# Two-block macaron network: a partial expert tile on two column groups, and a shifted copy of the window features for GpSimd

## The diff under test

Experts: the high and low parts of the hidden rows hold only the two whole tiles (256 rows). The last 52 rows are multiplied in plain fp32, straight from `h` and from the loaded second weight `w2s`, in two halves of 128 output columns: one half goes to output rows 0 to 51, the other to rows 64 to 115 of `pY`. For that `h` has 16 slots instead of 4, and `w2s` two buffers, each loaded when the expert before last has ended. VectorE takes the last tile in two additions.

Window attention: VectorE takes 252 tokens instead of 248. A second copy of the features, `feat_off`, is written by VectorE beside the first, at another offset; GpSimd reads it in the steps where `cols.start % 4` is 0 or 1. To make room, `xn` lies in the memory of `wideT` (and is written one step later), and the softmax keeps its maxima and sums in the same columns of PSUM, half of the heads in each bank, so that two of its operations are done in two halves.

```diff
@@ moe_experts
-        w1s, w2s = ph.sb("w1s", [P, DK, F]), ph.sb("w2s", [P, FK, D])
-        NR = 4
+        w1s = ph.sb("w1s", [P, DK, F])
+        w2s = [ph.sb(f"w2s{p}", [P, FK, D]) for p in range(2)]
+        NR = 2 * FK
...
-        hTh, hTl = ([ph.sb(f"hT{n}{p}", [P, FK, HC], F32R) for p in range(2)] for n in "hl")
+        hTh, hTl = ([ph.sb(f"hT{n}{p}", [P, FK, FULL], F32R) for p in range(2)] for n in "hl")
...
-                    sp.wait_ge(w2_split, after(e - 1))
-                    sp.dma_start(w2s[:], w2[at(e), :, :].rearrange("a (k q) d -> q (a k) d", q=P)
-                                 ).then_inc(w2_loaded, 16)
+                    sp.wait_ge(y_in_psum, after(NJ * (e - 2) + NJ - 1))
+                    sp.dma_start(w2s[p][:], w2[at(e), :, :].rearrange("a (k q) d -> q (a k) d", q=P)
+                                 ).then_inc(w2_loaded[p], 16)
...
-                for j, (at_row, n) in enumerate(stationary):
+                for j in range(whole):
...
+                pe.wait_ge(y_ready, after(NJ * e + NJ - 3))
+                for f in range(FK):
+                    for side in range(2):
+                        last = nc.tensor.matmul(pY[side * HALF:side * HALF + REST, whole % 2, 0:P],
+                                                h[:, FK * p + f, FULL:C], w2s[p][:, f, side * P:(side + 1) * P],
+                                                start=(f == 0), stop=(f == FK - 1))
+                last.then_inc(y_in_psum, 1)
...
-                    split(hTh[p][:, f, 0:C], hTl[p][:, f, 0:C], h[:, f % NR, :], CUTS * e + 2 + f, h_split)
+                    split(hTh[p][:, f, :], hTl[p][:, f, :], h[:, FK * p + f, 0:FULL], CUTS * e + 2 + f, h_split)
@@ window_attention
-    DVE_TOKENS = 248
+    DVE_TOKENS = 252
...
+        SHIFT = DVE_TOKENS - 2
+        feat_off = [ph.sb(f"feat_off{p}", [P, NG, W + GW - SHIFT + 2]) for p in range(2)]
...
+                        cols = slice(st + 1 + DVE_TOKENS, st + 1 + GW)
+                        later = feat[p][:, :, cols] if cols.start % 4 >= 2 else (
+                            feat_off[p][:, :, cols.start - SHIFT:cols.stop - SHIFT])
                         nc.gpsimd.tensor_tensor(
-                            pair[st % RING][:, :, DVE_TOKENS:GW], feat[p][:, :, st + 1 + DVE_TOKENS:st + 1 + GW],
+                            pair[st % RING][:, :, DVE_TOKENS:GW], later,
                             feat[p][:, :, W + DVE_TOKENS:W + GW], ALU.subtract).then_inc(s["diff_pool"], 1)
...
-                nc.vector.tensor_copy(feat[p][:, m, W:W + GW], pA[:, m % 2, :]).then_inc(s["f_ready"], 1)
+                nc.vector.tensor_copy(feat[p][:, m, W:W + GW], pA[:, m % 2, :])
+                nc.vector.tensor_copy(feat_off[p][:, m, 0:W + GW - SHIFT], pA[:, m % 2, SHIFT - W:GW]
+                                      ).then_inc(s["f_ready"], 1)
...
-                    if main and st == KW + 3 and not (isinstance(g, int) and g == G - 1):
+                    if main and st == 2 * KW and not (isinstance(g, int) and g == G - 1):
+                        dve.wait_ge(s["o_in_psum"], after(GT * (g - 1) - 1))
                         normalise(g + 1)
...
-                            nc.vector.tensor_tensor(bond, bond, spread(spread(top, 1, NW), 3, KW), ALU.subtract
-                                                    ).then_inc(s["soft_step"], 1)
+                            for b in range(2):
+                                last = nc.vector.tensor_tensor(halves(bond)[:, :, b], halves(bond)[:, :, b], of_head(b),
+                                                               ALU.subtract)
+                            last.then_inc(s["soft_step"], 1)
```

More of the change, by code:

```diff
@@ L548, in moe_experts @@
     whole = C // P
-    HC = math.ceil(C / 32) * 32
-    stationary = [(at_row, math.ceil(n / 32) * 32) for at_row, n in tiles]
+    FULL = whole * P
+    REST = C - FULL
+    HALF = P // 2
+    assert NJ == whole + 1 and REST <= HALF
     with ExitStack() as memory:
         ph = Phase(nc, memory, tag)
-        w1s, w2s = ph.sb("w1s", [P, DK, F]), ph.sb("w2s", [P, FK, D])
-        NR = 4
+        w1s = ph.sb("w1s", [P, DK, F])
+        w2s = [ph.sb(f"w2s{p}", [P, FK, D]) for p in range(2)]
+        NR = 2 * FK
         h = ph.sb("h", [P, NR, C])
@@ L571, in moe_experts @@
         b1_loaded, b1_in_psum, b1_ready = ph.sem("b1_loaded"), ph.sem("b1_in_psum"), ph.sem("b1_ready")
-        w1_loaded, w2_loaded = ph.sem("w1_loaded"), ph.sem("w2_loaded")
-        b2_loaded, x_loaded = ph.sems("b2_loaded"), ph.sems("x_loaded")
+        w1_loaded = ph.sem("w1_loaded")
+        w2_loaded, b2_loaded, x_loaded = ph.sems("w2_loaded"), ph.sems("b2_loaded"), ph.sems("x_loaded")
         stored = ph.pool_dma_sems("stored")
@@ L576, in moe_experts @@
             ph.sem(n) for n in ("xT_in_psum", "xT_ready", "h_in_psum", "h_ready", "y_in_psum", "y_ready"))
-        padded = ph.sem("padded")
         high_cut, w1_split, w2_split, x_split, h_split = (
@@ L583, in _ @@
         def _(sp):
-            for s in (w1_loaded, w2_loaded, *b2_loaded):
+            for s in (w1_loaded, *w2_loaded, *b2_loaded):
                 sp.sem_inc(s, 16)
@@ L626, in _ @@
             pe.wait_ge(b1_ready, 1)
-            pe.wait_ge(padded, 4)
             def expert(i, p, last_of_all=False):
@@ L642, in expert @@
                 pe.wait_ge(w2_split, after(e))
-                for j, (at_row, n) in enumerate(stationary):
+                for j in range(whole):
                     pe.wait_ge(y_ready, after(NJ * e + max(j - 2, -1)))
-                    rows = slice(at_row, at_row + n)
+                    rows = slice(j * P, (j + 1) * P)
                     for f in range(FK):
@@ L648, in expert @@
                             pe.wait_ge(h_split, after(FK * e + f))
-                        last = split_matmul(nc, pY[0:n, j % 2, 0:D], (hTh[p][:, f, rows], hTl[p][:, f, rows]),
+                        last = split_matmul(nc, pY[:, j % 2, 0:D], (hTh[p][:, f, rows], hTl[p][:, f, rows]),
                                             (w2h[p][:, f, :], w2l[p][:, f, :]), f == 0, f == FK - 1)
                     last.then_inc(y_in_psum, 1)
+                pe.wait_ge(y_ready, after(NJ * e + NJ - 3))
[5 more added lines that the diff above has]
+                last.then_inc(y_in_psum, 1)
             expert(0, 0)
@@ L681, in expert @@
                     act.wait_ge(h_split, after(FK * e + f - NR))
-                    nc.scalar.activation(h[:, f % NR, :], pH[:, f % NH, 0:C], ACT.Gelu,
+                    if f == 0:
+                        act.wait_ge(y_in_psum, after(NJ * (e - 2) + NJ - 1))
+                    nc.scalar.activation(h[:, FK * p + f, :], pH[:, f % NH, 0:C], ACT.Gelu,
                                          bias=b1T[:, f, at(e)]).then_inc(h_ready, 1)
@@ L696, in _ @@
                 dve.sem_inc(s, LEAD)
-            for p in range(2):
-                for part in (hTh[p], hTl[p]):
-                    nc.vector.memset(part[:, :, C:HC].bitcast(F32), 0.0).then_inc(padded, 1)
             def split(high, low, whole, cut, done):
@@ L714, in split_x, with cut_w2 @@
                 cut_low(nc.vector, xTl[p][:], pX[:, :, 0:C], xTh[p][:]).then_inc(x_split, 1)
-            def cut_w2(e, p):
-                dve.wait_ge(w2_loaded, landed(e))
+            def cut_w2(e, i, p):
+                dve.wait_ge(w2_loaded[p], landed(i))
                 dve.wait_ge(y_in_psum, after(NJ * (e - 1) - 1))
-                cut_high(nc.vector, w2h[p][:], w2s[:]).then_inc(high_cut, 1)
+                cut_high(nc.vector, w2h[p][:], w2s[p][:]).then_inc(high_cut, 1)
             split_w1(0, 0)
             split_x(0, 0)
-            cut_w2(0, 0)
+            cut_w2(0, 0, 0)
             def take_y(i, p, j):
@@ L732, in take_y @@
                 dve.wait_ge(y_in_psum, after(NJ * e + j))
-                n = tiles[j][1]
-                nc.vector.tensor_tensor(yo[p][0:n, j, :], pY[0:n, j % 2, 0:D], b2s[p][0:n, :],
-                                        ALU.add).then_inc(y_ready, 1)
+                if j < whole:
+                    nc.vector.tensor_tensor(yo[p][:, j, :], pY[:, j % 2, 0:D], b2s[p][:], ALU.add).then_inc(y_ready, 1)
+                    return
+                for side in range(2):
+                    cols = slice(side * P, (side + 1) * P)
+                    last = nc.vector.tensor_tensor(yo[p][0:REST, j, cols], pY[side * HALF:side * HALF + REST, j % 2, 0:P],
+                                                   b2s[p][0:REST, cols], ALU.add)
+                last.then_inc(y_ready, 1)
             def expert(i, p, last_of_all=False):
@@ L750, in expert @@
                 if not last_of_all:
-                    cut_w2(e + 1, 1 - p)
+                    cut_w2(e + 1, i + p, 1 - p)
                 take_y(i, p, 1)
@@ L769, in low_w2 @@
                 pool.wait_ge(high_cut, after(CUTS * e + 1))
-                cut_low(nc.gpsimd, w2l[p][:], w2s[:], w2h[p][:]).then_inc(w2_split, 1)
```

(42 more changed lines are left out.)

## What the kernel has to compute

```python
# experts: E = 32, D = 256, F = 1024, C = ceil(4096 * 2 / 32 * 1.2) = 308 rows for each expert
he = jax.nn.gelu(jnp.einsum('ecd,edf->ecf', xe, w1) + b1[:, None, :], approximate=False)
ye = jnp.einsum('ecf,efd->ecd', he, w2) + b2[:, None, :]
...
# window attention: 16 heads, BD = 16, window of delta = 64 tokens
strain = disp_win - disp[:, :, :, None, :]
fused = strain @ strain_fused_w.T + strain_fused_b
bond_feats, damage_feats = (fused[..., :BD], fused[..., BD:])
bond_logits = (gelu(bond_feats + pos_feat) @ bond_out_w.T)[..., 0]
damage = jax.nn.sigmoid((gelu(damage_feats) @ damage_out_w.T)[..., 0] + damage_out_b)
logits = bond_logits - damage * 10.0
weights = jax.nn.softmax(jnp.where(cmask, logits, -jnp.inf), axis=-1)
out = jnp.einsum('bhtw,bhtwd->bhtd', weights, val_win)
```

## Where the time went without the edit

| | before |
|---|---|
| median of 3 runs | 3549.67 us (3546.0 to 3551.44) |
| profiled execution, its own time | 3549.0 us |
| its span | 3547.4 us |
| TensorE busy in the span | 2873.8 us (81%) |
| VectorE busy | 2606.2 us (73%) |
| GpSimd busy | 1839.5 us (52%) |
| ScalarE busy | 1708.7 us (48%) |

### Its profile

How to read it: one execution, slowest core, us unless ns; L and a number is a source line. 1 busy time by engine, 2 the same in 40 slices (tenths; PEclk the granted TensorE clock), 3 DMA queues, 4 the chain that set the end, 5 groups by cost and what they waited for, 6 DMA issues and landing times. The chain is left out here.

```text
span 3547.4 us, 62031 instructions
## 1 busy us (share of the span) xinstructions
PE 2873.8 (81%) x21631; PEld 2089.3 (59%) x21631; DVE 2606.2 (73%) x4773; ACT 1708.7 (48%) x1742; POOL 1839.5 (52%) x1061
## 2 busy tenths in 40 slices
PE   4399999769889499999858976687877878776599
PEld 4399999746666399999737941132322323222398
DVE  7477777567777477777676656788887888888565
ACT  1132333223222133333232239899899998997022
POOL 4433333333332333333371049999999999997100
PEclk9999999979899699999958989899998999999799
DMA  5354555311110255445341000032130321313300
GB/s 205 127 175 169 173 166 177 115 40 31 37 39 22 101 170 173 169 165 178 115 113 35 0 31 1 7 72 48 37 72 8 72 53 32 72 24 75 77 24 24
DMA packets 241199, 303.77 MB, mean 86 GB/s; under 512 B 99012, under 2 KB 203752, under 8 KB 234984
## 3 DMA queue, kind: packets, MB, share of 16 engines
q1 hardware_dynamic: 214972, 246.06, 23.2%
q0 software_dynamic: 19456, 53.77, 4.4%
q10 hardware_dynamic: 6576, 1.37, 0.2%
HBM read 224.57 MB, written 72.37 MB: 84 GB/s over the span
## 5 line engine op out<-in xcount | busy, mean ns | idle before, releaser
L2231 POOL TENSOR_TENSOR window_pair<-window_feat 128x1056 f32<-128x1056 f32 x512 | 1117.8, 2232 | 45.5 <-PE window_pW L2098 32.9
L2186 ACT ACTIVATE window_pair<-window_pair,tables_offset 128x2048 f32<-128x2048 f32 x512 | 997.1, 1997 | 41.6 <-POOL window_pair L2231 21.9
L2098 PE MATMUL window_pW<-window_pair,tables_reduce 128*32 128x512 f32 x4096 | 567.6, 637 | 191.1 <-ACT window_pair L2186 176.5
L2291 DVE TENSOR_TENSOR window_pair<-window_feat,window_pB 128x992 f32<-128x992 f32 x512 | 600.4, 1181 | 61.7 <-PE window_pW L2098 60.5
L73 POOL TENSOR_TENSOR moe_experts_w2l<-moe_experts_w2s,moe_experts_w2h 128x2048 fp32r<-128x2048 f32 x64 | 295.3, 4613 | 608.3 <-DVE moe_experts_w2h L68 608.3
L682 ACT ACTIVATE moe_experts_h<-moe_experts_pH,moe_experts_b1T 128x308 f32<-128x308 f32 x512 | 257.0, 518 | 445.6 <-PE moe_experts_pH L82 416.9
L80 PE MATMUL moe_experts_pY<-moe_experts_w2h,moe_experts_hTh 128*128 128x256 f32 (+1 forms) x1536 | 440.9, 287 | 25.5 <-DVE moe_experts_yo L734 25.3
L82 PE MATMUL moe_experts_pY<-moe_experts_w2h,moe_experts_hTl 128*128 128x256 f32 (+1 forms) x1536 | 431.4, 281 | 0.0
L81 PE MATMUL moe_experts_pY<-moe_experts_w2l,moe_experts_hTh 128*128 128x256 f32 (+1 forms) x1536 | 431.1, 281 | 0.0
L68 DVE CAST moe_experts_hTh<-moe_experts_h 128x308 fp32r<-128x308 f32 x512 | 199.7, 390 | 242.9 <-ACT moe_experts_h L682 242.9
L2098 PEld LDWEIGHTS window_pW<-window_pair,tables_reduce 128*32 128x32 f32 x4096 | 90.5, 111 | 414.8 <-ACT window_pair L2186 278.1
(11 more groups left out here) (343 smaller groups left out, 5627.3 us busy)
## 6 DMA issues: line engine op xcount, KB each, us to landing
moe_experts_w1s<-in_L_ffn_w_dram SPq DMA_DIRECT2D x64, 1024.0 KB, 4.9
moe_experts_w2s<-in_L_ffn_w_dram SPq DMA_DIRECT2D x64, 1024.0 KB, 5.5
window_wide<-window_band SPq DMA_DIRECT2D x64, 512.0 KB, 6.2
moe_experts_xr<-xe SPq DMA_DIRECT2D x64, 256.0 KB
ye<-moe_experts_yo POOLq DMA_DIRECT2D x64, 256.0 KB, 5.4
window_band<-window_prob SPq DMA_DIRECT2D x32, 512.0 KB, 4.9
xe<-moe_route_zeros SPq DMA_DIRECT2D x9, 1024.0 KB, 16.2
moe_experts_b2s<-in_L_ffn_b_dram SPq DMA_DIRECT2D x64, 128.0 KB, 5.2
```

The costliest lines, as they stand in the source:

```text
L2098: last = nc.tensor.matmul(pW[q * FT:(q + 1) * FT, b, :], wt["reduce"][:, k].rearrange("p two h k -> p (two h k)"), pair[st % RING][:, q, : ...
L2186: nc.scalar.activation(pair[st % RING][:], pair[st % RING][:], ACT.Gelu, bias=wt["offset"][:, st:st + 1]).then_inc(s["gelu_ready"], 1)
L2231: nc.gpsimd.tensor_tensor(pair[st % RING][:, :, DVE_TOKENS:GW], feat[p][:, :, st + 1 + DVE_TOKENS:st + 1 + GW], feat[p][:, :, W + DVE_TOKE ...
L2291: nc.vector.tensor_tensor(pair[st % RING][:, :, 0:DVE_TOKENS].rearrange("p (b q) t -> p b q t", q=HALF), feat[p][:, :, st + 1:st + 1 + DVE ...
```

## A guess before measuring

The prediction took TensorE to bound the experts, and GpSimd, then ScalarE, the window stage. It took 77 us (experts) and 41 us (window stage) from 3549.7, about 3432 us, 8 times in 10 between 3385 and 3485 us.

## Timing with the edit

Change in run time: -1.7%.

The kernel after takes 3488.01 us (median of 4, 3482.45 to 3493.01) against 3550.48 us before: a ratio of 0.9825, interval 0.9813 to 0.9837. That is 62 us less where 118 were forecast, just outside the range.

The account below looks back on a forecast made before the run.

Parts of the forecast that it names:

- The partial tile on two column groups: Experts, TensorE: the partial tile's 2.85 us become some 2.0 us as eight overlapping pairs, 0.85 us for each of 64 experts.
- Most of the 0.49 us should go: Experts: VectorE cuts 256 columns instead of 308, so TensorE's wait before the partial tile shrinks by 0.35 us an expert.
- GpSimd's two kinds of steps: Window stage: subtractions cost 2.4 or 2.0 us; the second copy leaves only the fast kind, 1.97 us with four tokens fewer.
- ScalarE bounds, VectorE comes close behind: Window stage after the change: ScalarE at 2.08 us a step, taken as 2.14 for VectorE; 0.08 us over 512 steps, 41 us.
- The rival, that the column pairs might not overlap: Experts: sixteen products in a row take 4.2 us, 86 us lost, total about 3615 us; slower given 0.05.

## Looking back

### Why the prediction was wrong

**The partial tile on two column groups: the cost was right, the path was wrong.** The forecast was 2.0 us for the tile in place of 2.85; it takes 1.89 us. But all of that was counted as time of the expert, on the ground that TensorE had no other gap than a wait of 0.49 us for VectorE. This is the step that failed. The wait was a sign that TensorE alone did not set the pace, and it took up what was saved on the tile. With the short tile but VectorE's cut put back to its old 308 columns, the kernel took 3527.8 us, the experts ended 4.4 us later than before the change, and TensorE waited 1.18 us in each expert. (The last tile's two additions, which come with the change, make VectorE's work in an expert 0.18 us longer; they are in that run too.)

**What sets the expert after the change is a loop of VectorE and GpSimd.** GpSimd makes the low part of the second weight in 4.60 us. VectorE's first cast of the hidden rows falls into that time and is held until its end (2.07 us instead of 0.28). Then VectorE has 11.44 us of work before it releases GpSimd again: 16.2 us in all. With GpSimd's part halved, the kernel took 3449.9 us, 38 us less, no cast took more than 0.43 us, and TensorE's wait went to 0 and 0.29 us in turn. With 0.47 us more work for TensorE in each expert it took 3488.2 us, no more than without. Before the change this loop set only every second expert (16.58 us). In the others (16.93 us) the cast was not held, and the path led through TensorE's tile to ScalarE and back to VectorE; there a shorter tile could count, but only for the 0.35 us between the two as long as VectorE's work stayed what it was.

**"Most of the 0.49 us should go": it grew to 0.69.** The narrower cut did save VectorE time, and that is what the experts gained from: with the wide cut put back the kernel loses 40 us, since VectorE's work between GpSimd's two subtractions grows from 11.44 to 12.07 us. With the narrow cut and TensorE's tile at its old length it takes 3503.4 us, 15 us more than after the whole change, and the experts end 17.8 us earlier than before the change. So of the 35 us that the experts gave (77 were forecast) about 18 need only the narrower cut, and 17 the shorter tile as well; the short tile with the wide cut gives none.

**GpSimd's two kinds of steps: right, but not the pace of the stage.** The forecast read 2.4 and 2.0 us from the trace and expected the second copy to leave 1.97; it left 2.02 and 2.03. The failed step is that GpSimd set the pace in all 512 steps, at 2.22 us each, so that 0.08 us could be taken off each. (The 135 instructions in 300 us from which the 2.22 us came include 2 small copies; whole groups with a softmax beside them took 2.28 us a step.) Only the first of eight groups, with no softmax beside it, ran at GpSimd's pace: it fell from 138.9 to 126.6 us. The six groups behind it fell by 12.9 us together, 0.03 us a step; GpSimd's busy time in 300 us of them fell from 289.16 to 262.74 us, but its waits in the groups with softmax grew from 32 to 99 us. Undoing the copy costs 13 us, where GpSimd as the pace of all steps would have made it 82 (0.16 us over 512 steps). So the window stage gave 22 us where 41 were forecast.

**"ScalarE bounds, VectorE comes close behind": half right.** In the groups with softmax ScalarE loses time waiting for transposes that come behind VectorE's work, 45.9 us in 900; before the change it was 33.7, with 16.2 us more for GpSimd, of which 5.0 are left. With the softmax's maximum and subtraction taken from VectorE the kernel took 3472.1 us, 16 us less, and the wait for the transposes fell to 30.7 us. The rest was not isolated: a loss at the start of each group is one candidate that no run here tests.

**The rival, that the column pairs might not overlap, did not come about.** The main cause of the gain is thus 35 us in the experts from a shorter VectorE chain, half of them only together with the shorter tile, and 22 us in the window stage, about half of them in the one group that GpSimd did bound. (These are from one profiled execution, which gained 57 us; the medians differ by 62.) The main cause of the missing 56 us is that neither TensorE's work in the experts nor GpSimd's in most of the window stage set the pace by itself, as was assumed for all 64 experts and all 512 steps.

On the held cast, the Trainium skill, "SBUF — State Buffer", section "Terms", says that VectorE and GpSimd share a pair of ports which one instruction holds from its start to its end, while the other is fully blocked. The trace agrees: the cast of 2.07 us starts 2.69 us into GpSimd's subtraction and ends 0.16 us behind it.

### What to carry to other kernels

A short wait of the busiest engine, repeated in every turn of a loop, need not be a small loss beside a bound: it can mean that another loop is the bound. Follow the waited-for engine round until it comes back to itself, and count its work; where that loop is the longer one, a saving on the engine that waits is worth nothing until it is shorter. Likewise an engine that is busy 96% of a stretch need not set its pace: look for a stretch in which its neighbours have less to do, and compare the time of a step there.

### What the runs showed of the hardware

GpSimd's subtraction of two operands from SBUF depends on where the first one starts: with the same 1040 elements it takes 2.02 to 2.03 us when it starts 2 or 3 numbers past a multiple of four and the second operand at a multiple of four, and 2.21 us in the mean when all four offsets of the first occur in turn. Other offsets of the second were not tried.

Two plain fp32 products of 128 x 52 by 128 columns, on two column groups, go at 1.89 us for eight pairs, 0.24 us a pair; the three fp32r products of 256 columns which a pair replaces took 0.36 us (2.85 us for 24).
